# Edge attention of a graph layer: the one-hot matrix by node in bf16, the node rows in three bf16 parts

## What was changed

The fp32r `hotT` and its cast on ScalarE are gone: VectorE writes `hotTb` in bf16 directly, one block ahead instead of two, and the `psz` products read it. `xrp` gets three bf16 parts. ScalarE makes the high and the middle part (`split_high` at the start of a slot, `split_mid` where the casts of `hotT` were), VectorE the two remainders (`xrest` in `make_parts`, the low part in `make_low`). Each `psz` tile now has three 512-column products before its four transposes. SyncE also waits for `xrest` before it loads a window again.

```diff
-xrp = sb("xrp", [P, RING, 2, D], F32R)
+xrp = sb("xrp", [P, RING, 3, D], BF16); xrest = sb("xrest", [P, 1, D])
-hotT = sb("hotT", [P, RING, C * P], F32R)
...
                     if ahead_win:
                         sp.wait_ge(hott_made, 3 * k + 3)
                         settle()
+                        sp.wait_ge(xrest_made, k + 1)
+                        settle()
                         load_window(k + 3, r, extra)
...
             def make_parts(k, r, u):
                 dve.wait_ge(win_in[r], 64 * (u + 1))
-                if not (isinstance(k, int) and k < 3):
-                    dve.wait_ge(z_made, 6 * (k - 2))
-                dve.tensor_copy(xrp[:, r, 0, :], xrw[:, r, :]).then_inc(xh_made, 1)
...
                 dve.wait_ge(xh_made, k + 1)
-                dve.tensor_tensor(xrp[:, r, 1, :], xrw[:, r, :], xrp[:, r, 0, :], ALU.subtract).then_inc(xrp_made, 1)
+                if not (isinstance(k, int) and k < 1):
+                    dve.wait_ge(xrp_made, k)
+                dve.tensor_tensor(xrest[:, 0, :], xrw[:, r, :], xrp[:, r, 0, :], ALU.subtract).then_inc(xrest_made, 1)
+
+            def make_low(k, r):
+                dve.wait_ge(xmid_made, k + 1)
+                dve.tensor_tensor(xrp[:, r, 2, :], xrest[:, 0, :], xrp[:, r, 1, :], ALU.subtract).then_inc(xrp_made, 1)
...
-                        dve.wait_ge(otb_copied, 3 * (k - 2))
+                        dve.wait_ge(me_made, k - 2)
                 for g in range(g0, g1):
-                    dve.tensor_scalar(hotT[:, r, 512 * g:512 * g + 512], dstb[:, r, 512 * g:512 * g + 512],
+                    dve.tensor_scalar(hotTb[:, r, 512 * g:512 * g + 512], dstb[:, r, 512 * g:512 * g + 512],
                                       basep[:, r, 0:1], None, ALU.is_equal).then_inc(hott_made, 1)
...
-                if a and ahead > 1:
-                    make_parts(k + 2, far, u + 1 if r >= 1 else u)
+                if a and ahead > 0:
+                    make_parts(k + 1, far, u + 1 if r == 2 else u)
...
-                if a and ahead > 1:
-                    make_turned(k + 2, far, 0, 2)
+                if a and ahead > 0:
+                    make_turned(k + 1, far, 0, 2)
...
-                if a and ahead > 1:
-                    make_turned(k + 2, far, 2, G)
+                if a and ahead > 0:
+                    make_turned(k + 1, far, 2, G)
+                    make_low(k + 1, far)
...
         def _(act):
+            def split_high(k, r, u):
+                act.wait_ge(win_in[r], 64 * (u + 1))
+                if not (isinstance(k, int) and k < 3):
+                    act.wait_ge(z_made, 6 * (k - 2))
+                act.copy(xrp[:, r, 0, :], xrw[:, r, :]).then_inc(xh_made, 1)
+
+            def split_mid(k, r):
+                act.wait_ge(xrest_made, k + 1)
+                act.copy(xrp[:, r, 1, :], xrest[:, 0, :]).then_inc(xmid_made, 1)
...
+                if a and ahead > 0:
+                    split_high(k + 1, (r + 1) % RING, u + 1 if r == 2 else u)
                 if a:
                     leaky(0, 0)
...
                     act.copy(of_chunks(rh[:, :, 0, 0:HEADS]), by_group(psf)).then_inc(rh_made, 1)
+                if a and ahead > 0:
+                    split_mid(k + 1, (r + 1) % RING)
                 if a:
-                    if not (isinstance(k, int) and k < 3):
-                        act.wait_ge(me_made, k - 2)
-                    for g in range(G):
-                        act.wait_ge(hott_made, 3 * k + g + 1)
-                        act.copy(hotTb[:, r, 512 * g:512 * g + 512], hotT[:, r, 512 * g:512 * g + 512].bitcast(F32)).then_inc(otb_copied, 1)
                     act.wait_ge(hot_made, 3 * (k + 1))
...
-                    for part in range(2):
-                        pe.matmul(psz[:, n % 3, :], xrp[:, r, part, P * h:P * h + P], hotT[:, r, 512 * g:512 * g + 512], start=part == 0, stop=False)
+                    for part in range(3):
+                        pe.matmul(psz[:, n % 3, :], xrp[:, r, part, P * h:P * h + P], hotTb[:, r, 512 * g:512 * g + 512], start=part == 0, stop=False)
```

More of the change, by code:

```diff
@@ L224, in edges @@
         idx = sb("idx", [P, RING, C], I32); dstt = sb("dstt", [P, RING, C]); dstb = sb("dstb", [P, RING, BLOCK], I32); basep = sb("basep", [P, RING, 1]); pid = sb("e_pid", [P, 1]); base = sb("base", [P, RING, 1])
-        xrw = sb("xrw", [P, RING, D]); xrp = sb("xrp", [P, RING, 2, D], F32R); xl = sb("xl", [P, RING, C, XW]); px = sb("px", [P, RING, C, HEADS, HS])
+        xrw = sb("xrw", [P, RING, D]); xrp = sb("xrp", [P, RING, 3, D], BF16); xrest = sb("xrest", [P, 1, D]); xl = sb("xl", [P, RING, C, XW]); px = sb("px", [P, RING, C, HEADS, HS])
         rel = sb("rel", [P, RING, C])
-        hot = sb("hot", [P, RING, C, P], F32R); hotT = sb("hotT", [P, RING, C * P], F32R)
+        hot = sb("hot", [P, RING, C, P], F32R);
         s = sb("s", [P, 2, 512 * 3])
@@ L246, in edges @@
         hot_made = sem("hot_made"); hott_made = sem("hott_made"); basep_made = sem("basep_made"); z_made = sem("z_made"); s_made = sem("s_made"); e_made = sem("e_made"); e_kept = sem("e_kept"); lin_kept = sem("lin_kept")
-        rel_made = sem("rel_made"); xh_made = sem("xh_made"); xrp_made = sem("xrp_made")
-        et_made = sem("et_made"); reset_made = sem("reset_made"); scanned = sem("scanned"); fm_made = sem("fm_made"); fmt_made = sem("fmt_made"); rh_made = sem("rh_made"); rl_made = sem("rl_made"); rest_step = sem("rest_step"); hotb_made = sem("hotb_made"); split_step = sem("split_step"); ml_made = sem("ml_made"); mback_made = sem("mback_made"); vsum_made = sem("vsum_made"); otb_copied = sem("otb_copied")
+        rel_made = sem("rel_made"); xh_made = sem("xh_made"); xrp_made = sem("xrp_made"); xrest_made = sem("xrest_made"); xmid_made = sem("xmid_made")
+        et_made = sem("et_made"); reset_made = sem("reset_made"); scanned = sem("scanned"); fm_made = sem("fm_made"); fmt_made = sem("fmt_made"); rh_made = sem("rh_made"); rl_made = sem("rl_made"); rest_step = sem("rest_step"); hotb_made = sem("hotb_made"); split_step = sem("split_step"); ml_made = sem("ml_made"); mback_made = sem("mback_made"); vsum_made = sem("vsum_made")
         v_made = sem("v_made"); pen_made = sem("pen_made"); vs_made = sem("vs_made"); m_made = sem("m_made"); me_made = sem("me_made"); d_made = sem("d_made"); dm_made = sem("dm_made"); p_made = sem("p_made"); denominators_made = sem("denominators_made"); px_made = sem("px_made")
@@ L448, in first_hot @@
             def first_hot(k0):
-                for k in range(2):
-                    make_parts(k0 + k, k, k0 // RING)
-                    make_turned(k0 + k, k, 0, G)
+                make_parts(k0, 0, k0 // RING)
+                make_turned(k0, 0, 0, G)
+                make_low(k0, 0)
                 make_hot(k0, 0)
@@ L456, in slot @@
                 qc = (r + 1) % RING
-                far = (r + 2) % RING
+                far = (r + 1) % RING
                 bro = lambda i: ab[:, i, :].unsqueeze(2).to_broadcast([P, HEADS, HS])
@@ L544, in _, with first_split @@
         def _(act):
+            def split_high(k, r, u):
[6 more added lines that the diff above has]
+                act.copy(xrp[:, r, 1, :], xrest[:, 0, :]).then_inc(xmid_made, 1)
+            def first_split(k0):
+                split_high(k0, 0, k0 // RING)
+                split_mid(k0, 0)
             def slot(k, r, u, a, b, c, ahead=2):
@@ L589, in _ @@
             act.wait_ge(consts, 4)
-            pipeline(act, slot, nothing, 0, BLOCKS)
+            pipeline(act, slot, first_split, 0, BLOCKS)
             act.wait_ge(attin, 16 * 10)
@@ L593, in _ @@
             with act.If(more > 0):
-                pipeline(act, slot, nothing, BLOCKS, EXTRA)
+                pipeline(act, slot, first_split, BLOCKS, EXTRA)
         @block.tensor
```

## What the kernel has to compute

```python
x_l = (x @ Wl + bl).reshape(N, HEADS, OUT_DIM)      # 8 heads of 32
x_r = (x @ Wr + br).reshape(N, HEADS, OUT_DIM)
s = leaky_relu(x_l[src] + x_r[dst], 0.2)
e = einsum('ehd,hd->eh', s, att)
m = segment_max(e, dst, N)
p = exp(e - m[dst])
alpha = p / segment_sum(p, dst, N)[dst]
out = segment_sum(alpha[:, :, None] * x_l[src], dst, N)
```

## Where the time went without the edit

| | |
|---|---|
| median of 3 runs | 3560.44 us (3559.91 to 3565.91) |
| the profiled execution: own time, span | 3561.17 us, 3559.4 us |
| busy share: TensorE, VectorE, ScalarE, GpSimd | 90%, 72%, 45%, 57% |
| 1400 to 2000 us, busy of 600 us: TensorE, VectorE, ScalarE, GpSimd | 560.52, 525.31, 301.12, 458.71 us |
| the same stretch: granted TensorE clock, share of the DMA engines | 0.99, 0.63 |

### Its profile

How to read it: one execution, slowest core, us unless ns; L and a number is a source line. 1 busy time by engine, 2 the same in 40 slices (tenths; PEclk the granted TensorE clock), 3 DMA queues, 4 the chain that set the end, 5 groups by cost and what they waited for, 6 DMA issues and landing times. The chain is left out here.

```text
span 3559.4 us, 77276 instructions
## 1 busy us (share of the span) xinstructions
PE 3187.1 (90%) x21109; PEld 2277.4 (64%) x21110; DVE 2571.0 (72%) x7162; ACT 1605.7 (45%) x3039; POOL 2044.4 (57%) x2109
## 2 busy tenths in 40 slices
PE   8947999999999999999999999948999999499998
PEld 4425777777777777777777777724444444388887
DVE  7946888888888888888888888847777776122222
ACT  1113545454554555455545445416666666122222
POOL 4527777777777777777777777701222222344443
PEclk9978999999999999999999999979999999799999
DMA  9966666666666666666666666644555554466664
GB/s 285 337 206 190 184 187 186 183 186 187 183 184 188 188 182 185 190 188 185 181 190 183 183 187 190 160 99 133 190 185 174 193 173 151 120 184 179 180 178 136
DMA packets 409425, 654.12 MB, mean 184 GB/s; under 512 B 110283, under 2 KB 295540, under 8 KB 409182
## 3 DMA queue, kind: packets, MB, share of 16 engines
q1 hardware_dynamic: 307965, 357.22, 32.0%
q0 software_dynamic: 101376, 296.04, 29.6%
HBM read 499.17 MB, written 156.73 MB: 184 GB/s over the span
## 5 line engine op out<-in xcount | busy, mean ns | idle before, releaser
L384 POOL DMA_INDIRECT xl<-xl_d,idx x1584 | 1567.9, 990 | 491.6 <-issue 454.3
L553 ACT ACTIVATE s<-psz 128x512 f32<-128x512 f32 x792 | 477.8, 603 | 950.5 <-PE psz L618 511.7
L645 PE MATMUL psa<-px,hot 128*128 128x264 f32 x3168 | 807.5, 392 | 3.7 <-DVE px L535 3.7
L616 PE MATMUL psz<-hotT,xrp 128*128 128x512 f32 x1584 | 571.4, 442 | 160.7 <-DMA xl<-xl_d,idx 133.9
L645 PEld LDWEIGHTS psa<-px,hot 128*128 128x128 f32 x3168 | 564.5, 191 | 73.7 <-DVE px L535 3.8
L618 PE MATMUL psz<-ident,xl 128*128 128x128 f32 x3168 | 478.7, 274 | 0.0
L618 PEld LDWEIGHTS psz<-ident,xl 128*128 128x128 f32 x3168 | 397.3, 141 | 108.3 <-issue 1.4
L535 DVE TENSOR_TENSOR px<-xl,pse 128x1536 f32<-128x1536 f32 x264 | 449.7, 1742 | 0.3 <-ACT pse L582 0.3
L616 PEld LDWEIGHTS psz<-hotT,xrp 128*128 128x128 f32 x1584 | 240.0, 192 | 272.8 <-issue 174.3
L1571 PE MATMUL x_psy<-wd,x_hT 128*128 x1680 | 398.5, 381 | 0.2 <-issue 0.2
L1571 PEld LDWEIGHTS x_psy<-wd,x_hT 128*128 128x128 f32 x1680 | 304.0, 191 | 32.8 <-issue 0.6
(11 more groups left out here) (245 smaller groups left out, 4792.7 us busy)
## 6 DMA issues: line engine op xcount, KB each, us to landing
dstb<-dst_pad SPq DMA_DIRECT2D x132, 768.0 KB
H_d<-hrow SPq DMA_DIRECT2D x50, 1024.0 KB, 5.1
xl<-xl_d,idx POOLq DMA_INDIRECT x1584
st<-st_d SPq DMA_DIRECT2D x132, 136.0 KB
st_d<-new SPq DMA_DIRECT2D x132, 136.0 KB
xrw<-xr_d SPq DMA_DIRECT2D x132, 128.0 KB
n_st<-st_d SPq DMA_DIRECT2D x25, 544.0 KB, 6.0
x_row<-routed_d SPq DMA_DIRECT2D x105, 129.0 KB, 2.8
```

Source lines behind the costliest of these rows:

```text
L384: pool.indirect_dma_start(xl[:, r, j, :], None, xl_d[:, :], bass.IndirectOffsetOnAxis(idx[:, r, j:j + 1], 0)).then_inc(xl_in[r][j // 4], 16)
L553: act.activation(s[:, h, 512 * g:512 * g + 512], psz[:, n % 3, :], ACT.Relu, scale=0.8).then_inc(s_made, 1)
L616: pe.matmul(psz[:, n % 3, :], xrp[:, r, part, P * h:P * h + P], hotT[:, r, 512 * g:512 * g + 512], start=part == 0, stop=False)
L645: last = pe.matmul(psa[:, 0:HEADS * HS], hot[:, qc, j, :].bitcast(F32), px[:, qc, j, :, :].rearrange("p h f -> p (h f)"), start=j == 0, st ...
```

## On the chip

About level: a run takes 0.28% less time than it did.

The changed kernel takes 3552.52 us (median of 7, 3548.78 to 3556.07) against 3561.2 us (median of 7, 3559.91 to 3565.91) for the kernel before: a ratio of 0.9972, 95% interval 0.996 to 0.9983. It is 8.7 us faster in the medians. Another 12 runs of it on another chip gave 3554.99 us against 3559.46 us, ratio 0.9988 (0.9978 to 0.9997): 4.5 us in the medians. The gain is real in both, and small beside the scatter of the kernel before, whose runs of this study lie between 3548.4 and 3568.9 us.

A forecast was written before the change was run, and what follows sets the result against it. GpSimd's gathers were taken to set the edge stage's pace, TensorE close behind; +0.15 us per block in all, times 132 blocks, gave +20 us and 3580 us, range 3555 to 3612 us.

The forecast's parts named there:

- GpSimd's gathers set the pace of the edge stage: Edge stage, GpSimd: 12 gathers per block of 1536 edges follow one another without a pause, 15.5 us per block.
- the third product adds 0.6 to 1.3 us to TensorE's block of edges, likeliest 1.1: TensorE, psz tiles: a third 512-column product, six per block, costs 0.10 to 0.22 us per tile.
- TensorE had only 0.97 us to spare: TensorE, before the first psz products: idle 0.97 us per block is the slack, leaving about 0.15 us of added work uncovered.
- part of the delay comes back through px and the gathers: VectorE's px ends only a little in time for GpSimd; later px delays gathers, within +0.15 us per block in all.
- opposite case: Edge stage: three bf16 products cost hardly more than two, gathers set the pace; 3560 or 3550 us; over 0.2% faster: 0.11.

## Review

### Why the prediction was wrong

Forecast were 3580 us and a slower kernel, likeliest by 20 us; measured were 3552.5 us and a kernel 8.7 us faster, 0.9972 of the time before (0.9988 in a second set). Step by step:

**That GpSimd's gathers set the pace of the edge stage was right.** In every trace but that with a fourth product, the stage, from the first gather to the end of the last, is the busy time of the 1584 gathers plus 482.2 to 482.7 us (2050.3 us and 1567.9 before, 2041.3 and 1558.8 after). When a counting row that VectorE reads beside the gathers was put in PSUM, so that it no longer held gathers up, the changed kernel took 3534.1 us, 25.3 us less than the kernel before on that chip, with the work of no engine changed but where that row is read. The device times follow the gathers' busy time from trace to trace: 3567.9 us with 1574.1 us (the kernel before with longer tiles on TensorE), 3561.2 with 1567.9 (the kernel before), 3551.9 with 1559.0 (the kernel before with its running maxima in PSUM) and 3529.9 with 1539.0 (the counting row in PSUM).

**That the third product adds 0.6 to 1.3 us to TensorE's block of edges, likeliest 1.1, was right.** A psz tile went from 0.90 to 1.08 us. Cut TensorE's block where it goes from one group of products to the next, and take the shortest time of each of these segments over all blocks: they add up to 15.04 us where they were 14.08, 0.96 us more.

**That TensorE had only 0.97 us to spare was the step that failed.** It was read from the idle time in front of the psz products, 37.4 us in 600. Idle time is what is left when busy spans are taken off, which here gives 0.47 us less per block than counting from start to start. So counted, a block took 15.52 us on average in the kernel before, and its segments at their shortest 14.08 us: 1.44 us to spare, of which the change uses 0.96. A mean block of 15.46 us after the change leaves 0.42 us. That is where the limit lies: a fourth product, 1.30 us more per block, made the kernel 111 to 116 us slower than the changed one (3666.2 us in a single run), where this sum gives (15.04 + 1.30 - 15.46) x 132 = 116 us. And with the third product left out the kernel took 3554.7 us, where with it 3555.0 us were measured against an equal kernel before (3559.4 and 3559.5 us).

**That part of the delay comes back through px and the gathers was wrong.** The prediction held that VectorE frees the buffers only just in time, because the profile names px as what ended some of the 0.3 us in front of gathers. But this 0.3 us (0.305 on average) stands in front of every gather, waited for or not: none in the steady stage had more than 0.33 us. In the kernel before, the px that the first gather of a block needs ended 2.15 us before it at the least, and some 5.3 us on average. An added 0.2 or 0.4 us in VectorE's slot cannot reach GpSimd.

**That the time of a gather is fixed was assumed without a word, and here the gain lies.** The kernel is faster because its gathers are. The mean gather fell from 990 to 984 ns, which makes the stage 9.0 us shorter (8.6 us less busy time in a second trace); some of it is given back behind the last gather, where the blocks still open took 43.8 us and not 39.7 (40.4 in the second trace). An undisturbed gather takes 0.946 us; one that starts while VectorE runs an instruction with two operands in SBUF, or the is_equal that makes the one-hot matrix by node, ends 0.82 us after that instruction. In the kernel before, these meetings hold the gathers up for 69.5 us in all, in the changed one for 60.3 us (60.9 in its second trace). The instruction that makes `lastmax` gives 9.9 us of the difference (48 meetings, then 14), `hot` 6.5 us (109, then 85), and the node rows' parts give 2.7 us back. The two traces of the changed kernel agree to 0.7 us in the stage; of the kernel before there is one, in an execution of 3561.2 us, its median. The prediction had this only as a side of its opposite case ("if gathers come out denser", 3550 us), without a mechanism, so that this figure lies near the measured 3552.5 is luck.

**What brings about the fewer meetings is not settled.** Gathers and VectorE's instructions each keep their own beat, and which of them meet depends on where they stand to each other: in the kernel before, a gather started in the first 0.35 us of `lastmax` in 47 of the 122 blocks of the steady stage, in the changed one in 22 of 122. But no single part could be named as the one that does this. By itself each of two parts left the kernel before where it was: TensorE's tiles made longer (0.72 us per block, where the change adds 0.96) 1.0000 (0.9991 to 1.0009), the high cast moved to ScalarE 0.9995 (0.9984 to 1.0005). Taking the meetings with `lastmax` away outright, by moving its operand to PSUM, gave only 0.9996 (0.9986 to 1.0006). Why is open: in the one trace of it gathers met `hot`, `hotT` and the split of the node rows more (6.1 us together, against the 12.2 us saved at `lastmax`), but that trace is of one of its shortest executions, with a held-up time of 60.5 us. Taken from the changed kernel, the third product left a ratio of 0.9989 (0.998 to 0.9998), so it is not needed for the gain, and the high cast put back on VectorE gave 0.9999 (0.999 to 1.0008), so the gain may need that cast on ScalarE and something else of the change beside it; with a gain of 0.12 to 0.28% and intervals of 0.1% to either side, these runs cannot say more. Whether the look-ahead of one block or the bf16 output has a part in it was not tried.

**TensorE's clock is no part of it.** In the kernel before the granted clock fell to the lower of its two levels, 1.2 GHz, for 30.7 us between 400 and 2280 us, in eight stretches, seven of them right behind a wait of 1.8 to 2.1 us, such as this one of 2.07 us for gathered rows in the trace of the kernel before (a line of the timeline, and the window behind it with its granted clock, 0.51):

```profile
872.47 0.73 PE L616 MATMUL psz<-hotT,xrp 128*128 128x512 f32 x2 [2.07 <-DMA xl<-xl_d,idx]
```

```profile
873.70:877.10 3.40, 3.40 (x20) 0.95 (x19) 0.35 (x2) 0.11 (x1) 2.49 (x4) 0.51 0.53 153
```

In the changed kernel that happened not once in that part of the stage, and the granted clock of 1400 to 2000 us went from 0.99 to 1.00. But the kernel before with longer tiles also had only 6.8 us of it and was no faster, and the changed kernel with two products had 41.0 us and took 3554.7 us, no more than the changed kernel with three (3555.0).

### What to carry to other kernels

Read an engine's room from start to start, as the mean period less the sum of its shortest segments, and not from its idle column, before saying that added work will not fit. Where GpSimd issues indirect gathers back to back and they set the pace, their own duration is the quantity to lower: a VectorE instruction beside them with two SBUF operands can hold one up until it ends, and here the int32 comparison and the cast to fp32r with one did so too. Moving one operand to PSUM, a change of a few lines, took more time off here (20.0 us of the stage) than the rewriting of the stage did (9.0). Measure the median of several executions after such a move: the same for `lastmax` left the median where it was. Look whether a wait named in the profile is longer than the gap that stands there anyway.

### What the runs showed of the hardware

An undisturbed indirect gather of 128 rows took GpSimd 0.946 to 0.949 us (median, by trace), with 0.305 us to the next. One that met a VectorE instruction of certain kinds lasted until 0.82 us after that instruction's end, 1.0 to 1.23 us in all for most. In the kernel before this held for tensor_tensor and scalar_tensor_tensor with two operands in SBUF (109 of 111 in `hot`, 48 of 48 in `lastmax`), for tensor_scalar from int32 (116 of 119) and for the cast of 256 fp32 numbers to fp32r (10 of 10). It held for none of 390 gathers beside a tensor_tensor with an operand in PSUM. For the tensor_scalar it made no difference whether the output was fp32r or bf16 (116 and 112 meetings, 18.5 and 18.9 us). The is_equal of 512 int32 numbers took 487 ns with an fp32r output and 492 ns with a bf16 one.

A 512-column product in bf16 took 0.216 us from start to start (0.648 us for three), one in fp32r 0.27 us (0.55 for two); but from the start of the four fp32 transposes to the next product it took 0.44 us with bf16 products and 0.35 with fp32r ones, so that going over to three bf16 products cost 0.18 us a tile and not 0.10. In the kernel before it was 0.35 us only where an fp32r product came next: where the scores or the weighted sums came next, the same transposes took 0.43 us.
